# Expert loop of a graph and mixture-of-experts kernel: two pairs a round, second buffers for row numbers and results, scaling on ScalarE

### What is the reference?

```python
def _moe(tokens, router_w, w1, b1, w2, b2):
    probs = softmax(tokens @ router_w.T)
    rw, re = top_k(probs, 2)
    rw = rw / maximum(rw.sum(-1, keepdims=True), 1e-12)
    combine = zeros((N, E)).at[arange(N)[:, None], re].set(rw)
    out = tokens
    for e in range(8):
        h = gelu(tokens @ w1[e] + b1[e], approximate=False)
        y = h @ w2[e] + b2[e]
        out = out + combine[:, e:e + 1] * y
    return out
```

### What was edited?

The loop's body holds two pairs (s = 0, 1), and the number of rounds is the number of tiles divided by four, rounded up. ids and ye have two buffers for each half. When a tile has been loaded, VectorE takes its node numbers to tab_id and works out its weights in one instruction with an accumulated sum, to tab_c; row_meta and cof are gone. VectorE's order in a round is: keep of pair i + 2, result of pair i, hidden of pair i + 2 (before: keep and hidden of i + 1, result of i). ScalarE scales the result (weigh), behind its turns and ahead of the GELU. GpSimd waits on four semaphores, one for each buffer, where it waited on two.

```diff
--- before.py
+++ after.py
**Rows 3.** Groups -60,7 +60,9 **Rows 3.** Groups
     ACC_ROWS = (NT + 1) * P
     ACC_PARTS = 5
     assert N % ACC_PARTS == 0
-    MIN_PAIRS = (TOPK * N) // P // 2
+    MIN_QUADS = (TOPK * N) // P // 4
+    MAX_QUADS = (MAX_TILES + 3) // 4
+    assert 4 * MAX_QUADS + 4 <= MAX_TILES + 6
     NTAB = MAX_TILES + 6
     assert NCH <= P and NCH * CHUNK == E and ALL_ROWS <= P and ALL_ROWS * ALL_COLS == E
     assert max(IN_BATCH) <= BATCH and FIRST_OF[-1] + BATCH <= NB * BATCH
**Rows 3.** Groups -252,12 +254,12 **Rows 3.** Groups
         hb = [expert([D], F32) for _ in range(2)]
         ge = [expert([D], F32) for _ in range(2)]
         ge_t = [expert([D], F32) for _ in range(2)]
-        ye = [expert([D], F32) for _ in range(2)]
+        ye = [[expert([D], F32) for _ in range(2)] for _ in range(2)]
         ysum = [expert([D], F32) for _ in range(2)]
-        ids = [expert([1], U32) for _ in range(2)]
-        cof = [expert([1], F32) for _ in range(2)]
+        ids = [[expert([1], U32) for _ in range(2)] for _ in range(2)]
         match = [expert([TOPK], F32) for _ in range(2)]
-        row_meta = expert([NTAB, XW - D], F32)
+        tab_c = expert([NTAB], F32)
+        tab_id = expert([NTAB], F32)
         cnt = expert([NE], F32)
         end_i = expert([NE], I32)
         nt_i = expert([NE], I32)
**Rows 3.** Groups -283,8 +285,8 **Rows 3.** Groups
                  "masks", "prefix", "slots", "flag_out", "all_in", "all_free", "all_keys", "all_onehot",
                  "all_counted", "all_window", "all_kept", "all_done", "deg_eq", "deg_counted", "all_degrees",
                  "held", "pool_held", "pool_step", "z1_in", "table", "ends", "padded", "zeros", "meta_in",
-                 "ew_in", "xe_tr", "xe_t_in", "hid", "hb_in", "ge_in", "ge_tr", "ge_t_in", "ye_ps", "ye_in", "ye_taken",
-                 "added", "out_done"]
+                 "ew_in", "xe_tr", "xe_t_in", "hid", "hb_in", "ge_in", "ge_tr", "ge_t_in", "ye_ps", "ye_in",
+                 "added", "out_done", "ysum_in"]
         S = {n: sem(n) for n in names}
         NQ = 5
         y2_in = [sem(f"y2_in{c}") for c in range(NQ)]
**Rows 3.** Groups -293,7 +295,7 **Rows 3.** Groups
         run_in = [sem(f"run_in{q}") for q in range(2)]
         scattered = [sem(f"scattered{q}") for q in range(2)]
         xe_in = [sem(f"xe_in{h}") for h in range(2)]
-        ye_out = [sem(f"ye_out{h}") for h in range(2)]
+        ye_out = [[sem(f"ye_out{s}{h}") for h in range(2)] for s in range(2)]
 
         block = ctx.enter_context(nc.Block())
         runs_src = src[0:E].rearrange("(p c) -> p c", c=RUN)
**Rows 3.** Groups -408,7 +410,7 **Rows 3.** Groups
                 sp.dma_start(acc_dram[t * P:(t + 1) * P, :], uo).then_inc(S["u_out"], 16)
             pad_experts(sp, range(0, NE // 2))
             sp.wait_ge(S["table"], 1)
-            pairs = sp.value_load(npair_i[0:1, 0:1], min_val=MIN_PAIRS, max_val=(MAX_TILES + 1) // 2)
+            quads = sp.value_load(npair_i[0:1, 0:1], min_val=MIN_QUADS, max_val=MAX_QUADS)
 
             def rows_of_pair(i):
                 return [sp.value_load(tab_ri[0:1, bass.ds(i * 2 + h, 1)], min_val=0, max_val=NE * REGION)
**Rows 3.** Groups -420,7 +422,8 **Rows 3.** Groups
 
             first_rows = rows_of_pair(0)
             sp.wait_ge(S["padded"], 16 * NE)
-            sp.wait_ge(ye_out[1], 16)
+            for h in range(2):
+                sp.wait_ge(ye_out[1][h], 16)
             for q in range(2):
                 sp.wait_ge(scattered[q], 16 * TOPK * len(range(q, NT, 2)))
             load_pair(0, first_rows)
**Rows 3.** Groups -428,10 +431,13 **Rows 3.** Groups
             sp.wait_ge(S["xe_tr"], 1)
             sp.wait_ge(S["meta_in"], 2)
             load_pair(1)
-            with sp.Fori(0, pairs) as i:
-                sp.wait_ge(S["xe_tr"], i + 2)
-                sp.wait_ge(S["meta_in"], i * 2 + 4)
-                load_pair(i + 2)
+            with sp.Fori(0, quads) as n:
+                for s in range(2):
+                    sp.wait_ge(S["xe_tr"], n * 2 + (s + 2))
+                    sp.sem_inc(S["held"], 1)
+                    sp.wait_ge(S["meta_in"], n * 4 + (2 * s + 4))
+                    sp.sem_inc(S["held"], 1)
+                    load_pair(n * 2 + (s + 2))
 
             copy_out(sp, range(0, 3))
             sp.wait_ge(S["out_done"], 16 * ACC_PARTS)
**Rows 3.** Groups -499,8 +505,10 **Rows 3.** Groups
                     pool.sem_inc(S["tok_free"], 1)
 
             pool.wait_ge(S["zeros"], 1)
-            pool.dma_start(acc_dram[NT * P:, :], pad_t[:, 0:D]).then_inc(ye_out[0], 16)
-            pool.dma_start(xs_dram[NE * REGION:, :], pad_t).then_inc(ye_out[1], 16)
+            for h in range(2):
+                half = slice(h * (P // 2), (h + 1) * (P // 2))
+                pool.dma_start(acc_dram[NT * P:, :][half, :], pad_t[half, 0:D]).then_inc(ye_out[0][h], 16)
+                pool.dma_start(xs_dram[NE * REGION:, :][half, :], pad_t[half, :]).then_inc(ye_out[1][h], 16)
 
             pool.sem_inc(S["tok_free"], KEPT)
             to_scatter = [(t0 + q, j) for j, t0 in enumerate(FIRST_OF) for q in range(IN_BATCH[j])]
**Rows 3.** Groups -513,19 +521,21 **Rows 3.** Groups
 
             pool.wait_ge(S["table"], 1)
             pool.wait_ge(S["u_out"], 16 * NT)
-            pairs = pool.value_load(npair_i[0:1, 0:1], min_val=MIN_PAIRS, max_val=(MAX_TILES + 1) // 2)
-            with pool.Fori(0, pairs) as i:
-                for h in range(2):
-                    first = pool.value_load(tab_fi[0:1, bass.ds(i * 2 + h, 1)], min_val=0, max_val=MAX_TILES)
-
-                    pool.wait_ge(ye_out[0], (first + 1) // 2 * 16 + 16)
-                    pool.wait_ge(ye_out[1], first // 2 * 16 + 16)
-                    pool.wait_ge(S["ye_in"], i * 2 + h + 3)
-                    pool.sem_inc(S["pool_held"], 1)
-                    g.indirect_dma_start(acc_dram, bass.IndirectOffsetOnAxis(ap=ids[h], axis=0), ye[h], None,
-                                         compute_op=ALU.add).then_inc(ye_out[h], 16)
-            for h in range(2):
-                pool.wait_ge(ye_out[h], pairs * 16 + 16)
+            quads = pool.value_load(npair_i[0:1, 0:1], min_val=MIN_QUADS, max_val=MAX_QUADS)
+            with pool.Fori(0, quads) as n:
+                for s in range(2):
+                    for h in range(2):
+                        j = n * 4 + (2 * s + h)
+                        first = pool.value_load(tab_fi[0:1, bass.ds(j, 1)], min_val=0, max_val=MAX_TILES)
+
+                        for q in range(4):
+                            pool.wait_ge(ye_out[q // 2][q % 2], (first + (3 - q)) // 4 * 16 + 16)
+                        pool.wait_ge(S["ye_in"], n * 4 + (2 * s + h + 3))
+                        pool.sem_inc(S["pool_held"], 1)
+                        g.indirect_dma_start(acc_dram, bass.IndirectOffsetOnAxis(ap=ids[s][h], axis=0), ye[s][h], None,
+                                             compute_op=ALU.add).then_inc(ye_out[s][h], 16)
+            for q in range(4):
+                pool.wait_ge(ye_out[q // 2][q % 2], quads * 16 + 16)
             pool.sem_inc(S["added"], 1)
 
         def group_onehots(dve, group, slot):
**Rows 3.** Groups -955,12 +965,12 **Rows 3.** Groups
             of_pair = tab_ef.rearrange("p (i h) -> p i h", h=2)
             v.scalar_tensor_tensor(tab_ei, of_pair[:, :, 1:2].rearrange("p i h -> p (i h)"), float(NE),
                                    of_pair[:, :, 0:1].rearrange("p i h -> p (i h)"), ALU.mult, ALU.add)
-            link(v.tensor_scalar(npair_i[:, 1:2], total, 1.0, None, ALU.add))
-            v.tensor_scalar(npair_i[:, 0:1], npair_i[:, 1:2], 1, None, ALU.logical_shift_right).then_inc(S["table"], 1)
+            link(v.tensor_scalar(npair_i[:, 1:2], total, 3.0, None, ALU.add))
+            v.tensor_scalar(npair_i[:, 0:1], npair_i[:, 1:2], 2, None, ALU.logical_shift_right).then_inc(S["table"], 1)
 
             dve.wait_ge(S["ew_in"], 16 * 4 * NE)
             dve.wait_ge(S["table"], 1)
-            pairs = dve.value_load(npair_i[0:1, 0:1], min_val=MIN_PAIRS, max_val=(MAX_TILES + 1) // 2)
+            quads = dve.value_load(npair_i[0:1, 0:1], min_val=MIN_QUADS, max_val=MAX_QUADS)
 
             def experts_of(i):
                 both_of = dve.value_load(tab_ei[0:1, bass.ds(i, 1)], min_val=0, max_val=NE * NE - 1)
**Rows 3.** Groups -975,44 +985,33 **Rows 3.** Groups
             def keep_meta(i):
                 for h in range(2):
                     dve.wait_ge(xe_in[h], i * 16 + 16)
-                    v.tensor_copy(row_meta[:, bass.ds(i * 2 + h, 1), :].rearrange("p t c -> p (t c)"), xe[h][:, D:XW]
-                                  ).then_inc(S["meta_in"], 1)
-
-            def meta_of(i, h, lo, hi):
-                return row_meta[:, bass.ds(i * 2 + h, 1), lo - D:hi - D].rearrange("p t c -> p (t c)")
-
-            def result(i, es, first=False):
+                    j = i * 2 + h
```

(88 more changed lines are left out.)

### What did one profiled run look like?

How to read it: one execution, slowest core, us unless ns; L and a number is a source line. 1 busy time by engine, 2 the same in 40 slices (tenths; PEclk the granted TensorE clock), 3 DMA queues, 4 the chain that set the end, 5 groups by cost and what they waited for, 6 DMA issues and landing times.

```text
span 815.9 us, 14677 instructions
## 1 busy us (share of the span) xinstructions
PE 650.6 (80%) x3239; PEld 380.5 (47%) x3240; DVE 437.5 (54%) x1428; ACT 210.3 (26%) x447; POOL 215.4 (26%) x215
## 2 busy tenths in 40 slices
PE   1359999997999999999499999998067677688681
PEld 1145666564444444444244544444055455466560
DVE  3699999997223322233236666767624445444440
ACT  0017878786111111111001000000122222233220
POOL 4612232222000000000100434243614343444431
PEclk9859999999899999999789999999579999989886
DMA  3101111111111111111351367532314444443445
GB/s 100 39 6 39 51 39 43 47 39 39 49 59 51 45 58 58 56 45 53 128 151 52 113 213 225 172 112 94 131 44 77 72 65 72 78 77 58 74 78 170
DMA packets 63214, 64.68 MB, mean 79 GB/s; under 512 B 9614, under 2 KB 61150, under 8 KB 63112
## 3 DMA queue, kind: packets, MB, share of 16 engines
q1 hardware_dynamic: 51512, 47.72, 19.6%
q0 software_dynamic: 11040, 14.87, 9.8%
q10 hardware_dynamic: 640, 1.82, 0.7%
HBM read 36.51 MB, written 31.07 MB: 83 GB/s over the span
## 4 chain that ended last, share of the span: by engine, by line
PE 39%; DVE 16%; issue 15%; DMA 13%; POOL 5%; ACT 4%; DVEq 3%; SPq 2%; ACTq 0%; POOLq 0%
PE counts_ps L1106 19%; PE bank L1062 9%; DMA acc_dram<-adj 4%; PE counts_ps L1243 4%; PE counts_ps L552 4%; DMA adj<-xs_dram 4%; DVE onehots L539 3%; POOL xs_dram L493 3%; ACT adj L559 3%; POOL stat L486 1%; DMA xs_dram<-w,onehots 1%; DMA y<-y_dram 1%; SPq L414 1%; PE bank L1251 1%; DVE adj L992 1%
## 5 line engine op out<-in xcount | busy, mean ns | idle before, releaser
L1106 PE MATMUL counts_ps<-y,adj 128*128 128x512 f16 x1250 | 290.2, 382 | 10.7 <-DMA y<-y_dram 10.4
L1106 PEld LDWEIGHTS counts_ps<-y,adj 128*128 128x128 f16 (+1 forms) x1250 | 122.5, 100 | 153.3 <-issue 17.1
L525 POOL DMA_INDIRECT acc_dram<-adj x52 | 81.5, 1567 | 131.6 <-DVE adj L998 60.9
L1062 PE MATMUL bank<-w,rows 128*128 128x512 f32 x200 | 104.8, 628 | 3.6 <-DVE zt L676 1.4
L552 PE MATMUL counts_ps<-onehots 125*128 125x100 f16 x784 | 89.3, 271 | 13.3 <-DVE onehots L539 10.5
L552 PEld LDWEIGHTS counts_ps<-onehots 125*128 125x128 f16 x784 | 68.9, 118 | 56.5 <-DVE onehots L539 39.6
L559 ACT ACTIVATE adj<-counts_ps 128x800 f32 (+1 forms) x98 | 80.8, 836 | 30.9 <-PE counts_ps L552 29.0
L1227 PE MATMUL counts_ps<-ident,adj 128*128 128x128 f32 x112 | 23.6, 317 | 57.2 <-DMA adj<-xs_dram 56.9
L539 DVE TENSOR_TENSOR onehots<-iota,lo_t 125x1024 f16<-125x1024 f16 x98 | 67.3, 687 | 2.2 <-PE counts_ps L552 0.9
L1243 PE MATMUL counts_ps<-adj 128*128 x224 | 64.7, 440 | 1.7 <-ACT adj L1367 1.7
L776 DVE TENSOR_TENSOR rows<-rows,biases 128x256 f32<-128x256 f32 x25 | 10.6, 425 | 87.9 <-DMA rows<-z_dram 87.9
(11 more groups left out here) (214 smaller groups left out, 694.2 us busy)
## 6 DMA issues: line engine op xcount, KB each, us to landing
adj<-xs_dram SPq DMA_DIRECT2D x56, 132.0 KB, 2.8
z_dram<-zt SPq DMA_DIRECT2D x50, 128.0 KB, 1.7
rows<-z_dram SPq DMA_DIRECT2D x50, 128.0 KB, 2.1
rows<-in_x SPq DMA_DIRECT2D x48, 128.0 KB
adj<-in_L_ffn_w SPq DMA_DIRECT2D x16, 256.0 KB, 3.2
y_dram<-yo SPq DMA_DIRECT2D x25, 128.0 KB, 1.7
y<-y_dram SPq DMA_DIRECT2D x5, 640.0 KB, 8.0
acc_dram<-yo SPq DMA_DIRECT2D x25, 128.0 KB, 1.9
```

Of the source, the lines that this page charges most:

```text
L525: g.indirect_dma_start(acc_dram, bass.IndirectOffsetOnAxis(ap=ids[h], axis=0), ye[h], None, compute_op=ALU.add).then_inc(ye_out[h], 16)
L1062: last = te.matmul(bank[1][:, :], nrm_t[:, k * P:(k + 1) * P], w[:, k, :], start=(k == 0), stop=(k == KD - 1))
L1106: last = te.matmul(sums[:, s, :], adj[:, b, bass.ds(t * P, P)], y[:, b, :], start=(b == 0), stop=(b == NT - 1))
```

### How fast was the old version?

| | |
|---|---|
| median of 3 runs | 827.18 us (825.29 to 830.75) |
| the profiled execution, its own time | 817.62 us |
| its span, first to last instruction | 815.9 us |
| TensorE busy | 650.6 us, 80% of the span |
| VectorE busy | 437.5 us, 54% |
| ScalarE busy | 210.3 us, 26% |
| GpSimd busy | 215.4 us, 26% |
| mean granted TensorE clock | 0.921 |

### Faster or slower?

Faster: a run takes 6.7% less time than it did.

The changed kernel takes 772.11 us (median of 4 runs, 770.75 to 773.01) against 826.48 us before (825.29 to 830.75): the ratio is 0.933, with a 95% interval from 0.929 to 0.937. Where the other 10 us lie no trace shows. (A run counts as slow when it took over 1.5% more than the fastest run of its kernel; of all runs here these are two of the kernel with the result ahead of the keep, 798.65 and 802.39 us, beside its 785.86 and 795.79 us.)

What follows compares the result with a forecast made beforehand. The prediction took TensorE's 5.9 us a pair and the load cycle as nearly meeting limits, so 6.5 us a pair: 827.2 - 25 (loop) + 2 (tail) + 3 (stalls) = 807 us, range 797 to 821.

Steps and rivals of the forecast that it cites:

- The waits ahead of the change: At an expert's first tile: scatter landing, 3.85 us, holds VectorE's row-number copy, then the keep, address work and load, 3.26 us.
- TensorE's floor: TensorE's matmul time in the loop before, 152.6 us of 205, taken as a limit of 5.9 us for a pair.
- The load cycle: End of keep to landing of the next load, 5.3 us, plus about 0.9 us for the next keep and its waits.
- The sum: Loop of 25.5 pairs at 6.5 us, 166 against 191 us; with tail and stalls, 827.2 - 25 + 2 + 3 = 807 us.
- 3 us for stalls: Allowance in the loop for pairs that would still stall after the change: 3 us in all.
- The scatter chain: GpSimd's scatters in the loop: 1.55 us a tile plus 0.9 of registers and waits, about 145 us, below the loop.
- seven boundaries: Places in the loop's scatters that each make one step 4.8 us long, counted within GpSimd's about 145 us.
- Scaling on ScalarE: In the loop, the scaling of 0.35 us a tile leaves VectorE for ScalarE, which was busy only 57 of 205 us.
- The tail: After the loop: 2 us more, since the last scaling stands behind two turns on ScalarE.
- The rival: In the loop, ScalarE's order and GpSimd's four waits bring pairs to 7.8 us, kernel about 837 us; chance of over 1% slower 0.07.

### Why was the prediction wrong: the direction and the two causes were right, and what is left of a pair was sized too large?

**Main cause.** The time was predicted as 807 us, from 797 to 821; it was 772.1. The kernel went from 826.5 to 772.1 us because TensorE hardly waits any more for the load of its next rows. A load may start when the last columns of the rows before it have been taken out of their buffer (the keep, a copy by VectorE). The keep stood behind two waits of VectorE: the one for the matmul that gives a pair's result, and the one for the landing of the pair before's scatter, as row numbers and results had one buffer. The early keep goes ahead of both, and second buffers make the wait for the landing short. With the keep, the buffers and the scaling taken back together the kernel took 816.1 us, and TensorE's matmuls waited 40.5 us for loaded rows within the loop; with the second buffers alone put in, 796.9 us and 26.2 us; with the early keep on top of that, 772.0 us and 6.9 us. That the order works through the load is shown too: with the late order and a second set of row buffers it took 761.7 us, without a wait for rows in the loop. From before to after, these waits fell from 38.8 to 5.2 us, and TensorE's matmul time from 152.6 to 135.8 us, together 50.5 us, beside the 51.0 us by which the loop became shorter.

With the second buffers alone taken out of the changed kernel it took 802.9 us, but by another way: within the loop TensorE waited 0.2 us for rows and 28.6 us for the banks that its results go to. VectorE frees such a bank by its bias sum, and the wait for the landing stands ahead of that sum in the new code, where it stood behind it before.

**The waits ahead of the change, right.** The prediction read from the chain of waits that a landing holds the row-number copy, this the keep, and this the load. It gave the landing most of the weight. Starting from buffers, order and scaling all taken back (816.1 us), the buffers alone brought 19 us, the early keep with one buffer and the scaling on ScalarE 13 us, buffers and early keep together 44 us: more than the two single steps, in part perhaps because the early keep with one buffer ran into the wait for banks. VectorE's own waits for landings give no such size. They came to 14.5 us before and 6.6 us after, while the delay was handed on to the keep, the load and TensorE.

**TensorE's floor, mis-sized.** It was taken as 5.9 us for a pair, the busy time of the loop before, divided by 26. That time was measured at a mean granted clock of 0.90 (1.0 is the upper level, 2.4 GHz; the lower one is 1.2 GHz), with waits of the matmuls for rows of up to 3.2 us between. As the waits went, the clock rose to 0.98 (1.00 from 625 to 755 us) and the same matmuls took 135.75 / 26 = 5.2 us. A busy time that includes stretches at the lower level is no floor, as the change can give them back: here 16.9 us of the 54. The timeline and the granted clock before show one such stretch:

```profile
764.89 1.99 PE L1243 MATMUL counts_ps<-adj 128*128 x8 [0.18 <-ACT adj L1367]
...
771.55 0.59 PE L1227 MATMUL counts_ps<-ident,adj 128*128 128x128 f32 x2 [2.58 <-DMA adj<-xs_dram]
773.21 0.69 PE L1227 MATMUL counts_ps<-ident,adj 128*128 128x128 f32 x2 [1.07 <-DMA adj<-xs_dram]
...
774.96 3.62 PE L1243 MATMUL counts_ps<-adj 128*128 x8
```

```profile
764.00:766.00 2.00, 1.82 (x12) 1.00 0.56 62
...
774.00:776.00 2.00, 1.95 (x7) 0.50 0.20 10
```

Behind two waits for rows the granted clock was 0.50, and eight matmuls of the hidden layer took 3.62 us; ahead of them, at 1.00, the same eight took 1.99 us. The Trainium skill, page "TensorE: Matmul & The Clock Gate", Part 1, says that the throttled state is the default and that activity releases it. The two granted clocks of this case agree, 0.90 with 52 us and 0.98 with 21 us without a matmul.

**The load cycle, mis-sized.** The prediction put 5.3 us from the end of a keep to the landing of the next load, read at one place where the landing took 3.26 us from issue, and 0.9 us (an estimate) for the next keep: 6.2 us. Over all loads of rows the median from issue to landing was 2.8 us before and 2.3 us after. Of three cycles read one after the other in the changed kernel, the first is 4.5 + 0.5 = 5.0 us, the next 4.9 us, and the third 5.9 us. The 5.3 us came from one place of the chain, with a load well over the median.

**The sum.** From these two the prediction took 6.5 us for a pair and 166 us for the loop, and it added 3 us for stalls. Measured were 140.0 / 25.5 = 5.5 us and 140 us. That 1.0 us for each of 25.5 pairs is 26 us, and the 3 us for stalls, which are inside the 5.5 us, come on top: 29 of the 35 us between 807 and 772 us. The rest is the 10 us by which the medians differ more than the profiled executions, 1 us of tail and 1 us of the median of before, less the 5.5 us by which the first scatter came later, for which the prediction had no term. Most of that lies ahead of the loop, where TensorE turned its first rows 3.9 us later (599.7 against 595.8 us); and 3.6 us are there already in the graph layers, where GpSimd's write to the last rows of acc_dram starts at 405.1 against 401.5 us. Three other kernels with the code of the changed one up to there start it at 401.6 to 402.8 us, so it is no effect of the change that shows.

**The scatter chain, mis-sized but without effect on the sum.** GpSimd was put at 1.55 + 0.9 us a tile and about 145 us in all, "below the loop"; the whole loop took 140 us. Unheld, a scatter starts 0.30 us after the end of the one before, so an estimate is 52 x 1.85 + 7 x (4.8 - 1.85) = 117 us, with the prediction's seven boundaries of 4.8 us.

**Scaling on ScalarE, no gain.** The prediction counted it as relief for VectorE. With the scaling back on VectorE, and the rest as changed, the kernel took 772.0 us against 772.1, with VectorE busy for 87 of 160 us in the loop. As ratios to the kernel before, run beside each, that is 0.940 against 0.933, so some 5 us remain possible.

**The tail and the way to a slower kernel.** Two us were given to the tail; between the last scatter and the end of the span lie 0.9 us more. The rival, by which ScalarE's order and GpSimd's four waits would lengthen each pair to 7.8 us, didn't come true: with both, a pair of the changed kernel took 5.5 us. The four waits alone don't show as a loss either: the loop with them, but without the buffers, the early keep and ScalarE's scaling, took 186.5 us, not more than the 191.0 us of before.

**Open.** Some 7 us (0.8%) belong to the weights in one instruction, to the round of two pairs or to the moved wait for the landing. What the early keep brings with one buffer, without the wait for banks, was not measured. And 10 us of the gain in the medians are in no trace, since the profiled execution of the kernel before was that much nearer to the changed one.

### What carries over to other kernels?

Follow a buffer's release through every engine that has to act before it: here the load of the next rows waited for a copy of 0.2 us a tile, and the copy stood in program order behind a wait for a matmul and one for a landing. Take such copies out first, or give the loaded rows a second set of buffers, which brought more than the better order (761.7 against 772.1 us) even in the worse order. When you size what is left after a wait is gone, take the matmul time of stretches at the full granted clock and the median landing, not the busy time of the whole stalled loop and one landing of the chain: for the matmuls that is 5.2 us a pair here in place of 5.9.

### What did the runs show of the hardware?

The granted clock rose with the waits' end, from 0.90 to 0.98 over the loop, and the same 652 matmuls took 11% less time: the second largest part of the gain came without any change to TensorE's own matmuls. Behind waits for rows of 2.58 and 1.07 us the granted clock was 0.50, and eight matmuls took 3.62 us in place of 1.99. The landing of an accumulating scatter took 3.9 us in the median before (3.6 to 4.7) and 3.8 us after (3.7 to 4.3), though the tiles came a quarter closer together and the mean share of the DMA engines in use rose from 0.41 to 0.55.
